# Autocorrelation layer: a forward DFT split twice by parity of the frequency, with folded rows

**Trace summary.** How to read it: one execution, slowest core, us unless ns; L and a number is a source line. 1 busy time by engine, 2 the same in 40 slices (tenths; PEclk the granted TensorE clock), 3 DMA queues, 4 the chain that set the end, 5 groups by cost and what they waited for, 6 DMA issues and landing times.

```text
span 2763.7 us, 46441 instructions
## 1 busy us (share of the span) xinstructions
PE 2628.5 (95%) x18464; PEld 1275.9 (46%) x18464; DVE 1634.1 (59%) x3003; ACT 1573.9 (57%) x2687; POOL 289.4 (10%) x246
## 2 busy tenths in 40 slices
PE   7999999999899889999899999989989999999997
PEld 3334343343575557777223333258733343434433
DVE  6878788887474554442211221157687788878844
ACT  1777777877401112110678879941237777777763
POOL 2010101100001001111010110012211001010001
PEclk8999999999999999999999999999969899999988
DMA  5433352441100001001744545210042342333300
GB/s 119 72 44 45 46 60 50 49 48 33 62 1 31 1 16 54 1 1 36 113 58 72 67 65 67 64 51 1 13 60 51 47 72 31 43 61 45 41 1 31
DMA packets 68636, 125.65 MB, mean 45 GB/s; under 512 B 20979, under 2 KB 45118, under 8 KB 64966
## 3 DMA queue, kind: packets, MB, share of 16 engines
q1 hardware_dynamic: 67270, 120.25, 28.4%
q10 hardware_dynamic: 1152, 2.44, 0.4%
HBM read 42.11 MB, written 2.10 MB: 16 GB/s over the span
## 4 chain that ended last, share of the span: by engine, by line
PE 83%; DVE 8%; ACT 4%; issue 2%; SPq 2%; DMA 1%; ACTq 0%; POOL 0%; POOLq 0%; DVEq 0%
PE psum L202 40%; PE psum L748 20%; PE psum L213 13%; PE psum L2000 7%; DVE mpart L938 4%; ACT probs L816 3%; PE psum L308 1%; SPq L1054 1%; PE psum L1993 1%; PE psum L758 0%; PE psum L767 0%; DMA qst<-qp_lo 0%; DVE parts L1821 0%; DVE stats L335 0%; SPq L1055 0%
## 5 line engine op out<-in xcount | busy, mean ns | idle before, releaser
L816 ACT ACTIVATE probs<-psum 128x512 f32<-128x512 f32 (+3 forms) x2080 | 1267.1, 688 | 291.3 <-PE psum L202 282.9
L938 DVE TENSOR_REDUCE mpart<-psum 128x2 f32<-128x804 f32 x1024 | 972.3, 991 | 243.8 <-PE psum L202 231.8
L748 PE MATMUL psum<-probs,vt 128*17 128x512 f32 (+1 forms) x4992 | 664.8, 612 | 3.7 <-ACT probs L816 3.0
L202 PE MATMUL psum<-qst,kst 50*128 50x512 f32 (+3 forms) x2496 | 617.2, 446 | 17.9 <-ACT probs L816 7.8
L202 PE MATMUL psum<-kst,qst 48*128 48x402 f32 x2048 | 480.4, 418 | 25.3 <-DVE mpart L938 22.5
L202 PEld LDWEIGHTS psum<-qst,kst 50*128 50x128 f32 (+3 forms) x2496 | 289.7, 185 | 393.2 <-issue 206.9
L202 PEld LDWEIGHTS psum<-kst,qst 48*128 48x128 f32 x2048 | 233.9, 195 | 308.0 <-DVE mpart L938 180.4
L748 PEld LDWEIGHTS psum<-probs,vt 128*17 128x17 f32 (+1 forms) x4992 | 92.7, 96 | 215.8 <-issue 179.3
L213 PE MATMUL psum<-wv,ctxT 128*32 128x256 f32 (+1 forms) x2448 | 172.7, 401 | 0.4 <-DVE kp_lo L919 0.4
L213 PE MATMUL psum<-ctxT,wk 128*32 128x512 f32 (+1 forms) x1536 | 146.6, 507 | 10.8 <-DMA ctxT<-in_ctxT 9.3
L2045 ACT ACTIVATE inner<-psum 128x512 f32<-128x512 f32 x32 | 19.1, 598 | 214.6 <-PE psum L2000 214.6
(11 more groups left out here) (323 smaller groups left out, 2643.4 us busy)
## 6 DMA issues: line engine op xcount, KB each, us to landing
kst<-kp_hi SPq DMA_DIRECT2D x144, 200.1 KB, 5.9
ctxT<-in_ctxT SPq DMA_DIRECT2D x36, 512.0 KB, 5.4
kst<-kp_lo SPq DMA_DIRECT2D x72, 200.1 KB, 5.4
qst<-qp_hi SPq DMA_DIRECT2D x144, 64.0 KB, 4.6
kst<-kp_hi SPq DMA_DIRECT2D x84, 100.1 KB, 2.9
qst<-qp_lo SPq DMA_DIRECT2D x72, 64.0 KB, 5.1
kst<-kp_lo SPq DMA_DIRECT2D x42, 100.1 KB, 3.0
stage<-in_L_ffn_W SPq DMA_DIRECT2D x16, 256.0 KB, 3.9
```

What stands on the lines that cost most here:

```text
L202: last = e.matmul(dst, lhsT, rhs, start=i == 0, stop=i == len(pairs) - 1)
L748: t = e.matmul(c.bank(self.acc)[32 * h:32 * h + VW, :], self.vt[0:kn, kc, self.head(g, h), :], p[0:kn, h % self.wide, :], start=kc == 0, s ...
L816: e.activation(self.probs[n % slots][0:kn, :, :], c.psum[0:kn, k:k + self.wide, :], ACT.Exp if softmax else ACT.Sigmoid, scale=DH ** -0.5) ...
L938: e.tensor_reduce(self.mpart[:, :, p * (SEQ // P) + qt, i], c.psum[:, k:k + 2, 0:MAX_WIDTH], AX.X, ALU.max).then_inc(c.drained(k), 1)
```

**Starting point.**

- time, median of 3 runs: 2775.83 us (2765.03 to 2779.04)
- profiled execution, its own time: 2765.47 us
- its span: 2763.7 us
- mean granted TensorE clock: 0.954
- PE busy: 2628.5 us (95%)
- DVE busy: 1634.1 us (59%)
- ACT busy: 1573.9 us (57%)
- POOL busy: 289.4 us (10%)

**Reference program.**

```python
# query: layernorm(x), (4, 512, 256); key = value = ctx_1024, cut to 512 rows; H = 16 heads
Q = (query @ Wq + bq).reshape(B, L, H, Dk).transpose(0, 2, 1, 3)      # K, V likewise
Qf = jnp.fft.rfft(Q, axis=2)
Kf = jnp.fft.rfft(K, axis=2)
corr = jnp.fft.irfft(Qf * jnp.conj(Kf), n=L, axis=2)
corr_mean = corr.mean(axis=-1)
w, idx = jax.lax.top_k(corr_mean, top_k)                              # top_k = 6
w = softmax(w)
rolled = take_along_axis(V, (arange(L) + idx) % L)
out = einsum('bhk,bhkld->bhld', w, rolled)
x = x + out.transpose(0, 2, 1, 3).reshape(B, L, d) @ Wo + bo
```

**Change tried.** The rows of a batch (and the columns of the context, ahead of its transposes) are folded: the sum and the difference of the two halves of time, and of the sum again the sum and the difference of its halves. The columns of the table are permuted to the frequencies 0 mod 4, then 2 mod 4, then the odd ones. A DFT step then has four matmuls of 128, 128, 256 and 256 columns, where it had four of 512. The folds run on GpSimd, but for the rows of batch 0, which VectorE makes and folds within the phase before. The loads of the context of batches 0 and 1 are issued in the phase before as well. The `spectrum`, product and inverse steps keep their code; the inverse table has its rows permuted in the same way.

```diff
--- before.py
+++ after.py
@@ -1238,8 +1238,8 @@
 class FeedForward0:
 
 
-    def __init__(self, c, norm, f, later):
-        self.c, self.norm, self.f, self.later = c, norm, f, later
+    def __init__(self, c, norm, f, later, following):
+        self.c, self.norm, self.f, self.later, self.following = c, norm, f, later, following
 
     def place(self, sc):
         c = self.c
@@ -1285,6 +1285,7 @@
             placed += spread(ready, g - 0.9, g - 0.15) + spread(main, g, g + 1)
             if g + 1 < BATCH:
                 placed += spread(self.norm.steps(f + 1, g)[:6], g + 1.1, g + 1.9)
+        placed.append((BATCH - 0.5, ("l1_rows", f + 1, 0)))
         self.order = in_order(placed)
         for step in self.order:
             c.number(step, ring if step[0] in ("logits", "f0_turn", "f0_experts", "f0_biases", "n_turn") else None)
@@ -1409,6 +1410,9 @@
                 e.wait_ge(*self.added)
                 e.wait_ge(c.filled(k), v)
                 e.tensor_tensor(c.x[:, t, :], c.x[:, t, :], c.bank(k)[:, 0:DM], ALU.add).then_inc(c.drained(k), 1)
+            elif kind == "l1_rows":
+                e.wait_ge(*self.rows_read(2))
+                self.following.rows_made(e, step)
             elif kind.startswith("n_"):
                 norm.vector(e, step)
             elif kind.startswith("g_"):
@@ -1423,7 +1427,9 @@
                 self.norm.gpsimd(e, step)
 
     def sync(self, e):
-        pass
+
+        e.wait_ge(self.c.sem("f0_we_lo"), KC * E0 // 2)
+        self.following.load_context(e, range(2))
 
 
 class Autocorrelation:
@@ -1490,10 +1496,12 @@
         for b in mine:
             placed += spread(self.norm.steps(f, b)[:6], 0.02, 0.9)
         for b in range(BATCH):
-            at = max(b - 0.6, -0.1)
-            placed += [(at, ("l1_rows", f, b))]
-            placed += spread([("l1_crow", f, b, t0) for t0 in (0, 2)], b - 0.12 if b else 0.18, b - 0.05 if b else 0.24)
-            placed += spread([("l1_dft", f, src, b, i) for src in "hc" for i in range(KC)] + self.spectrum_steps("q", b)
+            if b:
+                placed += [(b - 0.75, ("l1_rows", f, b)), (b - 0.74, ("l1_fold", f, "h", b))]
+            placed += [(b - 0.8, ("l1_fold", f, "c", b))]
+            placed += spread([("l1_crow", f, b, t0) for t0 in (0, 2)], b - 0.12 if b else 0.4, b - 0.05 if b else 0.44)
+            turned, mixed = [("l1_dft", f, "h", b, i) for i in range(KC)], [("l1_dft", f, "c", b, i) for i in range(KC)]
+            placed += spread(turned + (mixed + self.spectrum_steps("q", b) if b else self.spectrum_steps("q", b) + mixed)
                              + self.spectrum_steps("k", b) + [("l1_prod", f, b)], b, b + 0.98)
             placed += [(BATCH + 0.1 * b, ("l1_bias", f, b))]
 
@@ -1526,6 +1534,38 @@
     def spectrum_steps(self, name, b):
         return [("l1_spec", self.f, name, b, f0) for f0 in (0, 2)]
 
+    def both_parts(self, ap):
+
+        return ap.rearrange("p (part n) -> p part n", part=2)
+
+    def fold_rows(self, e, own, b):
+
+        rows, tmp = self.hrows[b % 2], self.parts[1]
+        lo, hi = rows[:, 0:2, :], rows[:, 2:4, :]
+        if b:
+            e.wait_ge(*self.rows_folded(b - 1))
+        e.tensor_tensor(tmp[:, :, :], lo, hi, ALU.add)
+        a = own.count(e.tensor_tensor(hi, lo, hi, ALU.subtract))
+        e.wait_ge(own.sem, a)
+        e.tensor_tensor(rows[:, 0, :], tmp[:, 0, :], tmp[:, 1, :], ALU.add)
+        return e.tensor_tensor(rows[:, 1, :], tmp[:, 0, :], tmp[:, 1, :], ALU.subtract)
+
+    def fold_context(self, e, own, b):
+
+        cols, tmp = self.ctx[b], self.parts[0]
+        lo, hi = cols[:, :, 0:2 * P], cols[:, :, 2 * P:4 * P]
+        if b:
+            e.wait_ge(self.c.sem("l1_ctx_folded"), b)
+        e.tensor_tensor(tmp[:, :, :], lo, hi, ALU.add)
+        a = own.count(e.tensor_tensor(hi, lo, hi, ALU.subtract))
+        e.wait_ge(own.sem, a)
+        e.tensor_tensor(cols[:, :, 0:P], tmp[:, :, 0:P], tmp[:, :, P:2 * P], ALU.add)
+        return e.tensor_tensor(cols[:, :, P:2 * P], tmp[:, :, 0:P], tmp[:, :, P:2 * P], ALU.subtract)
+
+    def rows_folded(self, b):
+
+        return (self.c.sem("l1_rows_folded"), b) if b else (self.c.sem("l1_first_folded"), 1)
+
     def columns(self, n):
 
         return slice(n * self.HALF, (n + 1) * self.HALF)
@@ -1549,7 +1589,7 @@
                     e.wait_ge(c.drained(k), v - 1)
             if kind == "l1_crow":
                 _, _, b, t0 = step
-                e.wait_ge(c.sem(f"l1_ctx_in{b}"), 16)
+                e.wait_ge(c.sem("l1_ctx_folded"), b + 1)
                 for j in range(2):
                     for q in range(KC):
                         at = (KC * j + q) * P
@@ -1560,12 +1600,16 @@
                 if b == i == 0 and src == "h":
                     self.wait_weights(e)
                 if src == "h":
-                    e.wait_ge(c.sem("l1_rows_made"), c.nth["l1_rows", f, b])
+                    e.wait_ge(*self.rows_folded(b))
                 else:
                     for t0 in (0, 2):
                         e.wait_ge(*self.made(("l1_crow", f, b, t0)))
                 rows = (self.hrows if src == "h" else self.crows)[b % 2]
-                mm(e, bank, [(rows[:, q, i * P:(i + 1) * P], self.fwd[:, q, :]) for q in range(FC)]).then_inc(c.filled(k), 1)
+                at = slice(i * P, (i + 1) * P)
+                for q, cols in ((0, slice(0, P // 2)), (1, slice(P // 2, P))):
+                    mm(e, self.both_parts(bank)[:, :, cols], [(rows[:, q, at], self.both_parts(self.fwd[:, 0, :])[:, :, cols])])
+                mm(e, self.both_parts(bank)[:, :, P:2 * P], [(rows[:, 2 + q, at], self.both_parts(self.fwd[:, q, :])[:, :, P:2 * P])
+                                                             for q in range(2)]).then_inc(c.filled(k), 1)
             elif kind == "l1_spec":
                 _, _, name, b, f0 = step
                 for i in range(KC):
@@ -1673,15 +1717,7 @@
         for step in self.order:
             kind = step[0]
             if kind == "l1_rows":
-                b = step[2]
-                if b >= 2:
-                    e.wait_ge(*self.seen(("l1_dft", f, "h", b - 2, KC - 1)))
-                e.wait_ge(c.dve.sem, self.norm.root)
-                for i in range(4):
-                    t = 4 * b + i
-                    a = e.tensor_scalar(self.hrows[b % 2][:, i, :], c.x[:, t, :], c.meanvar[:, t, 0:1], c.rstd[:, t:t + 1],
-                                        ALU.subtract, ALU.mult)
-                a.then_inc(c.sem("l1_rows_made"), 1)
+                self.rows_made(e, step)
             elif kind == "l1_spec" and step[4] == 0:
                 _, _, name, b, f0 = step
                 k, v = c.at(step)
@@ -1741,6 +1777,21 @@
             else:
                 self.norm.vector(e, step)
 
+    def rows_made(self, e, step):
+
+        c, (_, f, b) = self.c, step
+        if b >= 2:
+            e.wait_ge(*self.seen(("l1_dft", f, "h", b - 2, KC - 1)))
+        e.wait_ge(c.dve.sem, self.norm.root)
+        for i in range(4):
+            t = 4 * b + i
+            a = e.tensor_scalar(self.hrows[b % 2][:, i, :], c.x[:, t, :], c.meanvar[:, t, 0:1], c.rstd[:, t:t + 1],
+                                ALU.subtract, ALU.mult)
+        a.then_inc(c.sem("l1_rows_made"), 1)
+        if b == 0:
+            e.wait_ge(c.sem("l1_rows_made"), 1)
+            self.fold_rows(e, c.dve, b).then_inc(c.sem("l1_first_folded"), 1)
+
     def correlate(self, e, b):
 
         c, f = self.c, self.f
@@ -1811,6 +1862,10 @@
             e.wait_ge(*self.made(("l1_spec", f, "v", b, f0)))
         if c.nth[step] > 1:
             e.wait_ge(c.sem("l1_out_made"), c.nth[step] - 1)
+        else:
+
+            e.wait_ge(c.sem("l1_ctx_folded"), BATCH)
+            e.wait_ge(*self.rows_folded(BATCH - 1))
         if b >= 2:
             e.wait_ge(*self.seen(("l1_time", f, b - 2, KC - 1)))
         o, vf, (p1, p2) = self.delayed[b % 2], self.vf[b], self.parts
@@ -1838,16 +1893,27 @@
                 e.wait_ge(c.sem("l1_rows_made"), c.nth["l1_rows", f, b])
                 bo = self.bo[:, :].unsqueeze(1).to_broadcast([P, 4, DM])
                 e.tensor_tensor(c.x[:, ts, :], c.x[:, ts, :], bo, ALU.add).then_inc(c.sem("l1_biased"), 1)
+            elif step[0] == "l1_fold":
+                _, _, src, b = step
+                if src == "c":
+                    e.wait_ge(c.sem(f"l1_ctx_in{b}"), 16)
+                    self.fold_context(e, c.pool, b).then_inc(c.sem("l1_ctx_folded"), 1)
+                else:
+                    e.wait_ge(c.sem("l1_rows_made"), c.nth["l1_rows", f, b])
+                    self.fold_rows(e, c.pool, b).then_inc(c.sem("l1_rows_folded"), 1)
             elif self.following.owns(step):
                 self.following.gpsimd_step(e, step)
             else:
                 self.norm.gpsimd(e, step)
 
-    def sync(self, e):
+    def load_context(self, e, batches):
         c = self.c
-        for b in range(BATCH):
+        for b in batches:
```

(10 more changed lines are left out.)

**Estimate beforehand.** TensorE was taken to set the pace during the forward DFTs, VectorE around batch 2 after the change. Terms -36 - 3.5 + 2 + 5 + 4 + 1 + 2 made about -26 us: 2750 us, range 2735 to 2765.

**Outcome.** Change in run time: -0.46%.

| | before | after |
|---|---|---|
| time, median of 20 runs | 2780.47 us (2765.03 to 2791.57) | 2765.38 us (2752.53 to 2778.24) |
| ratio | | 0.9954, 95% interval 0.9938 to 0.9971 |
| profiled execution, its own time / span | 2765.47 / 2763.7 us | 2763.67 / 2761.9 us |
| mean granted clock of it | 0.954 | 0.944 |

A forecast was written before the change was run, and what follows sets the result against it.

The forecast's parts named there:

- GpSimd and VectorE holding each other up: In VectorE's dependent chain of top values and delay terms: stalls of its operations while GpSimd runs its folds, +4 us.
- Shorter transforms: Forward DFTs on TensorE: passes of 128 and 256 columns replace 512, 22.7 us for 58.4 us, -36 us.
- Head of the phase: Phase start: most of the 3.5 us wait goes with batch 0's rows ready; context transposes waiting for GpSimd return 2 us.
- VectorE bounds the stretch around batch 2: Around batch 2: with less TensorE work, VectorE's dependent chain sets the pace, so some 5 us of the saving is lost.
- More gaps and a lower clock: On TensorE: more gaps and a lower granted clock give back 2 us.
- The fold of batch 0 in the phase before: Phase before: VectorE's fold of batch 0 and the fuller end of that phase cost 1 us.
- The strongest way to no gain at all: All batches: 25 us of folds fall on the chain, short matmuls cost 0.2 us or more; about 2782 us; slower 0.06.

**Why the forecast had the direction and missed the size.**

**The main cause.** The change was forecast to save 26 us, for 2750 us in all; the measured time was 2765.38 us. It saved 10.1 us in the stretch that it touches, from the last expert matmul of the phase before to the first of the phase behind (198.4 to 188.3 us), and 0.46%, about 13 us, in the whole. What ate most of the missing gain is the order of GpSimd's list: its four additions of the output bias, 10 us of work that was spread out before, were pushed into one block behind the last fold, right beside VectorE's dependent chain of delay terms. While it ran, VectorE's operations took 2.4 to 2.7 us instead of 0.53 and 0.68 us, and TensorE's wait for the delay kernel rose from 1.4 to 13.4 us. With the additions held back until behind that chain, all work kept, the wait was 5.4 us and the stretch 177.9 us, 10.4 us shorter (5.9 us less idle time of TensorE, 4.5 us less busy time); with them cut out, so that the output lacks most of the bias, it was 177.4 us. In the whole time this gain is not resolved: 0.9939 of the kernel before (0.9911 to 0.9966) against 0.9954 (0.9938 to 0.9971). The step that failed is the forecast's term for GpSimd and VectorE holding each other up, 4 us. It covered the folds alone, and the sum had no term for the additions: it counted what the change adds to GpSimd, and not what that pushes back of the work already there, though the trace of before showed an addition of 2.3 us per 1024 columns holding up a VectorE operation.

**Shorter transforms, forecast -36 us: right within 1.4 us.** Matmuls that read the forward table were busy for 66.13 us of the stretch before and 31.58 us after (windows of the tile fwd alone, before and after; this includes 64 small ones of the delay kernel, as many in both):

```profile
842.40:1040.80 198.40, 66.13 (x192) 32.24 (x192) 0.95 0.05 16
```

```profile
851.00:1039.30 188.30, 31.58 (x192) 27.95 (x192) 0.86 0.04 12
```

That is 34.6 us. 32 passes, half of 128 and half of 256 columns, started within 5.24 us (872.72 to 877.96 us), 0.16 us each, where the forecast had 0.13 and 0.225 us.

**Head of the phase, forecast -3.5 + 2 us: measured -0.1 us, by another way.** The forecast took away the 3.5 us wait for the first rows and gave 2 us back for the context's transposes, which would wait for GpSimd. The wait became 1.8 us, now for VectorE to empty the banks of the phase before. The context's transposes did not wait for GpSimd: its first fold ended at 862.55 us and they began at 862.76 us. What came back was two waits of 0.78 us for ScalarE's copies: in batch 0 the projections now stand directly behind the transforms whose copies they read, while the kernel before had other matmuls between them. The forecast did not count this new order; no run has it alone.

**VectorE bounds the stretch around batch 2, forecast 5 us: right within 1 us.** With GpSimd's folds and additions both cut to one column, TensorE's two waits there were 3.2 and 5.4 us against 1.4 and 3.3 us before, 4.0 us more.

**GpSimd and VectorE holding each other up, forecast 4 us: right for the folds, missing for the rest.** The folds' arithmetic was worth 3.1 us (177.4 us with the additions cut, 174.3 us with the folds cut as well); the additions 10.9 us (188.3 to 177.4 us). One fold took 4.0 us on GpSimd, where the forecast had 3.5 us.

**More gaps and a lower clock, forecast 2 us: too small.** TensorE's busy time fell by 25.9 us in all, though the transforms alone fell by 34.6 us: 8.7 us went into matmuls that the change leaves alone. They ran at a lower clock behind some of the waits. Windows of the 20 us behind the wait for the delay kernel, in the kernel before (wait of 1.4 us), after (13.4 us) and with the additions held back (5.4 us):

```profile
922.20:942.20 20.00, 19.95 (x92) 13.77 (x93) 6.96 (x15) 3.65 (x7) 0.00 (x0) 1.00 0.00 1
```

```profile
922.40:942.40 20.00, 19.97 (x98) 17.75 (x99) 7.04 (x15) 4.46 (x8) 0.00 (x0) 0.75 0.00 1
```

```profile
926.40:946.40 20.00, 20.00 (x113) 17.98 (x114) 9.02 (x17) 4.66 (x9) 8.53 (x4) 0.90 0.00 1
```

A granted clock of 0.75 is a mixture of 2.4 GHz and 1.2 GHz. Likewise the eight passes behind the wait for the cross spectrum took 3.59 us after a wait of 3.3 us and 5.55 us after one of 6.9 us (before, then after):

```profile
901.62 3.59 PE L202 MATMUL psum<-inv,cross 128*32 128x512 f32 x8 [3.26 <-DVE cross L1784]
```

```profile
894.19 5.55 PE L202 MATMUL psum<-inv,cross 128*32 128x512 f32 x8 [6.91 <-DVE cross L1835]
```

The Trainium skill, page "TensorE: Matmul & The Clock Gate", section "HAM oscillation — how this bites in real kernels", describes the same: long gaps of TensorE return it to the half-rate clock. The trace agrees, with 3.59 against 5.55 us for the same eight passes.

The loss does not follow the length of the wait, though. With the folds and the additions both cut to one column TensorE waited only 3.2 us for the delay kernel, and the 20 us behind it still had a clock of 0.77:

```profile
907.80:927.80 20.00, 19.99 (x99) 17.79 (x100) 7.03 (x15) 4.46 (x8) 0.00 (x0) 0.77 0.00 1
```

The matmuls that the change leaves alone took 8.7 us more than before in the changed kernel, 4.2 us more with the additions held back, 6.1 us more with them cut out, and 8.1 us more with the folds cut as well, where the waits were shortest. So a lower clock came with the change, but how much of the 8.7 us belongs to the block of additions is not shown.

**The fold of batch 0 in the phase before, forecast 1 us: nothing.** From its first to its last expert matmul that phase took 114.7 us before and 114.6 us after.

**The strongest way to no gain at all**, in which GpSimd's folds and VectorE's operations lock each other out through all batches and the short matmuls cost no less than 0.2 us each, was right in its mechanism and wrong in the source: GpSimd did lock VectorE out in the chain, but with the old additions far more than with the new folds, and the short matmuls cost 0.16 us each, about what the trace of before had said.

The sum of what was measured in the stretch: -34.6 us of transforms, +8.7 us of other matmuls at a lower clock, +15.8 us of waits (12.0 for the delay kernel, 3.9 for the two cross spectra, -0.1 at the head and in batch 0) make -10.1 us. With the additions held back the same sum is -34.6 + 4.2 + 9.9 = -20.5 us, 5 us short of the forecast: 1.4 us in the transforms, 1.4 us at the head and 2.2 us in the clock.

**What to carry to other kernels.**

When a change adds steps to an engine that walks one ordered list, look at what already stands behind them: cheap work that used to run early, because nothing was ahead of it, is pushed back to wherever the new steps end. Ask then which chain of VectorE runs beside GpSimd at that moment, since the block of 10.0 us cost it 8.0 us here, in four operations that each took some 2 us more. Look also at the small steps that others wait for: with each addition moved right behind its batch's fold, the wait for the delay kernel fell to 7.5 us, but GpSimd's step of the normalisation came later, TensorE waited 4.8 us for the folded rows of batch 2, and the stretch was only 3.0 us shorter. And do not price TensorE's waits by their length alone: the matmuls behind them can be slower too (8.7 us here, beside 15.8 us of waits).

**What the runs showed of the hardware.**

In the changed kernel not all of VectorE's operations were held up by GpSimd's tensor_tensor. The tensor_tensor with both inputs in SBUF was (0.68 to 2.71 us), and, not expected, so was the tensor_scalar with a single tensor as its input (0.53 to 2.64 us). The tensor_reduce between two stretched products kept its 0.69 us, and the scalar_tensor_tensor that reads PSUM took 0.67 us inside a run of stretched ones:

```profile
889.10 0.69 DVE L1815 TENSOR_REDUCE cross<-prod 128x32 f32<-128x512 f32 x1
889.70 1.18 DVE L1808 TENSOR_TENSOR prod<-freq 128x512 f32<-128x512 f32 x1
...
909.73 0.67 DVE L1729 SCALAR_TENSOR_TENSOR freq<-bq,psum 128x512 f32<-128x512 f32 x1
```

(Timeline of VectorE in the changed kernel; GpSimd runs a fold beside each of these lines.) The Trainium skill, page "SBUF — State Buffer", section "Who interferes with whom", has this as an exclusive lock on a port pair that the two engines share, taken by GpSimd and by VectorE's operations with two SBUF inputs or in a two-port mode, which tensor_scalar can enter, and not by tensor_reduce. The four kinds of lines here agree with it.
